# Low parts of tables and packed units subtracted from a copy of the value in PSUM

## What was changed

ScalarE writes a copy of the whole value into PSUM banks that stand empty at that time, and VectorE subtracts the high part (SBUF) from that copy in place of the value in SBUF. A table's copy takes both gram banks; the packed units' copy takes half of its elements in gram bank 1 and half in MLP bank 0, so that the copy and the subtraction each become two instructions. New waits keep the banks apart: a table's copy waits for the subtraction of the table before, and TensorE waits for the packed subtraction ahead of M0's dense products (before: behind them) and ahead of the gram round 1. The split of the last group, the dense features, hidden1 and the weights stay as they are.

```diff
+        table_copy = gram_ps[0:HOT_P, :, :].rearrange("p a b -> p (a b)").rearrange("p (j d) -> p j d", d=P)
+
+        def half_of(at):
+
+            return at.rearrange("p (s c q) -> p s c q", s=BLOCK // 2, c=CHUNKS)
+
+        HALF_PACKED = BLOCK // 2 * CHUNKS * GROUP_BLOCKS
+        packed_copy = [half_of(gram_ps[0:UNIT_P, 1, 0:HALF_PACKED]), half_of(mlp_ps[0:UNIT_P, 0, 0:HALF_PACKED])]
+        packed_half = [slice(0, BLOCK // 2), slice(BLOCK // 2, BLOCK)]
...
             def units_upper(g, landing=packed_raw):
 
                 act.wait_ge(units_packed, 16 * (g + 1))
+                act.wait_ge(mlp_copied, MLP_USES * g + 1)
+                for copy, s in zip(packed_copy, packed_half):
+                    nc.scalar.copy(copy, landing[:, s])
                 nc.scalar.copy(packed_hi[:, :, :, :], landing).then_inc(units_hi, 1)
...
                 act.wait_ge(raw_loaded[k], 16 * 2)
+                if k == 0:
+
+                    act.wait_ge(banks_zeroed, 1)
+                else:
+
+                    act.wait_ge(lo_split, k)
+                nc.scalar.copy(table_copy, raw_tables[k])
                 nc.scalar.copy(table_hi[:, k], raw_tables[k]).then_inc(hi_split, 1)
...
             def split_lo(k):
                 dve.wait_ge(hi_split, k + 1)
-                lower(raw_tables[k], table_hi[:, k], table_lo[:, k]).then_inc(lo_split, 1)
+                lower(table_copy, table_hi[:, k], table_lo[:, k]).then_inc(lo_split, 1)
...
-            def units_lower(g, landing=packed_raw):
+            def units_lower(g):
 
                 dve.wait_ge(units_hi, g + 1)
-                lower(landing, packed_hi[:, :, :, :], packed_lo[:, :, :, :]).then_inc(units_lo, 1)
+                for copy, s in zip(packed_copy, packed_half):
+                    last = lower(copy, packed_hi[:, s], packed_lo[:, s])
+                last.then_inc(units_lo, 1)
...
                     pe.wait_ge(early_copied, ROUNDS * g + r - 1)
+                if r == 1 and not first:
+
+                    pe.wait_ge(units_lo, g)
...
                         pe.wait_ge(dense_split_lo, g + 1)
+                        pe.wait_ge(units_lo, g + 1)
                     three_products(out, (w1d_hi[:, h], w1d_lo[:, h]), (dense_hi[:, :, :], dense_lo[:, :, :]), True, False)
-                    if m == 0:
-
-                        pe.wait_ge(units_lo, g + 1)
```

## The program it belongs to

```python
e = jnp.stack([tbl_0[ids[:, 0]], ..., tbl_25[ids[:, 25]]], axis=1)          # 2048 x 26 x 128
combined = jnp.concatenate([dense[:, None, :], e], axis=1)                  # 2048 x 27 x 128
interactions = jnp.einsum('bnd,bmd->bnm', combined, combined)
z = jnp.concatenate([dense, interactions[:, _TRIU_I, _TRIU_J]], axis=1)
h = jnp.concatenate([z, dense], axis=1)
h = jnp.maximum(h @ W_top1 + b_top1, 0.0)                                   # 512
h = jnp.maximum(h @ W_top2 + b_top2, 0.0)                                   # 256
y = h @ W_top3                                                              # 2048 x 1
```

## Where the time went without the edit

| | |
|---|---|
| time, median of 3 runs | 390.28 us (389.74 to 390.9) |
| the profiled execution | 388.04 us, span 386.1 us, mean granted TensorE clock 0.973 |
| busy: PE, PEld | 334.1 us (87%), 298.8 us (77%) |
| busy: POOL (GpSimd) | 270.2 us (70%) |
| busy: DVE (VectorE), ACT (ScalarE) | 259.6 us (67%), 183.5 us (48%) |
| subtractions of the nine tables (DVE, 125x1024) | 1.2 us each |
| subtractions of the packed units (DVE, 126x768, seven) | 1.18 us each |
| chain that ended last | PE 64%, POOL 10%, issue 7%, DVE 7%, DMA 7%, ACT 4% |

### Its profile

The page is one execution under the profiler, slowest core; times in us unless marked ns, Lnnn a source line. Parts: engine busy times, 40 slices in busy tenths (PEclk is TensorE's granted clock), DMA queues, the critical chain, the costliest instruction groups (busy, mean ns, idle before and its releaser), DMA issues.

```text
span 386.1 us, 13472 instructions
## 1 busy us (share of the span) xinstructions
PE 334.1 (87%) x6164; PEld 298.8 (77%) x6164; DVE 259.6 (67%) x203; ACT 183.5 (48%) x281; POOL 270.2 (70%) x277
## 2 busy tenths in 40 slices
PE   0967895968999999999999999999999999988747
PEld 0756784858988888978898898888898889867646
DVE  4799687973857876696757876678676777615211
ACT  3453563514545545545464454544554545445414
POOL 6787777777777777777777777777777777775000
PEclk9999998986999999999999999999999999998989
DMA  7991413341123311241124212241124111331020
GB/s 191 247 223 42 129 51 110 115 148 56 51 70 104 93 51 54 70 143 52 56 65 130 65 57 61 72 132 51 56 66 142 51 56 51 104 91 49 3 89 0
DMA packets 19047, 33.28 MB, mean 86 GB/s; under 512 B 5989, under 2 KB 11857, under 8 KB 18992
## 3 DMA queue, kind: packets, MB, share of 16 engines
q0 software_dynamic: 8768, 17.88, 16.6%
q1 hardware_dynamic: 10224, 14.55, 12.8%
HBM read 28.77 MB, written 3.68 MB: 84 GB/s over the span
## 4 chain that ended last, share of the span: by engine, by line
PE 64%; POOL 10%; issue 7%; DVE 7%; DMA 7%; ACT 4%; POOLq 0%; SPq 0%; DVEq 0%
PE hot_ps L659 15%; PE mlp_ps L659 12%; PE gram_ps L689 11%; POOL rows L372 10%; PE transpose_ps L626 7%; PE mlp_ps L695 5%; PE mlp_ps L696 5%; PE mlp_ps L697 4%; PE hot_ids_ps L635 3%; DMA rows<-table,ids_sb 3%; DVE one_hot L523 2%; DVE units L512 2%; PE mlp_ps L732 2%; ACT embed_t L445 1%; DVE packed_lo L534 1%
## 5 line engine op out<-in xcount | busy, mean ns | idle before, releaser
L372 POOL DMA_INDIRECT rows<-table,ids_sb x272 | 269.3, 990 | 83.5 <-issue 80.8
L523 DVE TENSOR_TENSOR one_hot<-hot_ids_ps,row_numbers_sb 125x2048 fp32r<-125x2048 f32 x72 | 165.2, 2297 | 69.1 <-PE hot_ids_ps L635 65.0
L659 PE MATMUL hot_ps<-one_hot,table_hi 125*128 125x256 f32 x320 | 85.6, 303 | 6.5 <-DVE table_lo L534 3.6
L659 PE MATMUL hot_ps<-one_hot,table_lo 125*128 125x256 f32 x320 | 82.0, 292 | 0.0
L659 PEld LDWEIGHTS hot_ps<-one_hot,table_hi 125*128 125x128 f32 x320 | 64.4, 201 | 8.6 <-issue 8.6
L659 PE MATMUL mlp_ps<-one_hot,table_hi 125*128 125x256 f32 x256 | 65.0, 292 | 5.1 <-issue 3.7
L659 PEld LDWEIGHTS hot_ps<-one_hot,table_lo 125*128 125x128 f32 x320 | 64.5, 201 | 0.0
L659 PE MATMUL mlp_ps<-one_hot,table_lo 125*128 125x256 f32 x256 | 62.6, 282 | 0.0
L689 PE MATMUL gram_ps<-embed_t 128*27 128x27 f32 x4096 | 54.4, 196 | 8.9 <-ACT embed_t L445 2.0
L689 PEld LDWEIGHTS gram_ps<-embed_t 128*27 128x27 f32 x4096 | 45.4, 106 | 20.6 <-issue 14.6
L390 ACT COPY embed_t<-transpose_ps 128x512 f32<-128x512 f32 (+1 forms) x48 | 55.0, 1145 | 3.6 <-PE transpose_ps L626 3.2
(11 more groups left out here) (70 smaller groups left out, 394.1 us busy)
## 6 DMA issues: line engine op xcount, KB each, us to landing
rows<-table,ids_sb POOLq DMA_INDIRECT x272, 2.5
embed_t<-table SPq DMA_DIRECT2D x8, 448.0 KB
bounce<-units SPq DMA_DIRECT2D x8, 448.0 KB, 2.7
scratch<-bounce SPq DMA_DIRECT2D x7, 378.0 KB
dense_sb<-dense_t SPq DMA_DIRECT2D x8, 128.0 KB, 2.4
scratch<-w SPq DMA_DIRECT2D x1, 512.0 KB
scratch<-w_units SPq DMA_DIRECT2D x2, 252.0 KB
scratch<-table SPq DMA_DIRECT2D x1, 448.0 KB
```

Source lines behind the costliest of these rows:

```text
L372: nc.gpsimd.indirect_dma_start(rows[:, t2, f - 1, :], None, tables[table], bass.IndirectOffsetOnAxis(ids_sb[:, tile, table:table + 1], 0)) ...
L523: nc.vector.tensor_tensor(one_hot[:, k % RING], ids.to_broadcast([HOT_P, HOT_STEPS, GROUP]), row_numbers_sb[:, :, None].to_broadcast([HOT_ ...
L659: last = nc.tensor.matmul(hot_bank(n), table[:, n, step, :], one_hot[:, k % RING, step, :], start=(step == 0 and table is table_hi), stop= ...
```

## A guess before measuring

It took TensorE's own chain as the bound, with the gathers setting the end by 1.65 us. Terms +5.7 + 0.3 - 1.65 gave +4.3 us, lowered to +3.5: 393.8 us, range 388.4 to 397.0 us.

## Measured

The edit cost 1.4% of the run time.

The changed kernel took 395.85 us (median of ten runs, 392.8 to 397.43) against 390.19 us, a ratio of 1.0142 with a 95% interval of 1.011 to 1.0175: it is 5.7 us slower. The two profiled executions lie further apart than the medians (396.87 us with a span of 394.9 us, and 388.04 us with 386.1 us), so stages are compared by their pace rather than by the end. The ratios leave out executions more than 1.5% above the fastest of their kernel (four of ten in the first experiment, three in the second, one in the fourth, at granted clocks like those of the rest), so a ratio can differ from the medians beside it.

The account below looks back on a forecast made before the run.

Parts of the forecast that it names:

- TensorE's own chain, not the gathers, carries the middle of the kernel: Middle groups: TensorE never waits for gathered rows; only its last transposes, at 356.30 us, waited 1.65 us.
- A gather beside a subtraction with two SBUF inputs loses time, 8.4 us in all: GpSimd's gathers: 5.2 us lost over nine tables, 3.2 us over seven packed subtractions; most returns with one PSUM input.
- Freed gathers give back 1.65 us at the end, no more: Last transposes: of the 8.4 us freed on GpSimd, the end can use only the 1.65 us wait for rows.
- 0.95 us in each of groups 2 to 7, 0.6 for a later packed_lo and 0.36 for the moved dense products: TensorE ahead of each group's first layer: packed_lo some 0.6 us later, dense products behind it another 0.36 us.
- In the table stage the copies mostly hide, 0.3 us: Table stage: VectorE sets the pace and ScalarE's copies mostly hide, adding 0.3 us.
- Part of TensorE's delay is taken up later, so 3.5 us rather than 4.3: Whole kernel: the terms sum to +4.3 us, but later waits may absorb part of TensorE's delay, so +3.5 us.
- the forecast's first term, 5.7 us for the groups: Groups 2 to 7: about 0.95 us more in each, 5.7 us together; in group 1 TensorE arrives late anyway.
- The strongest other way, copies hidden and 388.6 us: ScalarE's copies hidden, TensorE loses nothing, freed gathers return the whole 1.65 us: 388.6 us; chance of faster 0.17.

Follow-up runs that it names:

- the first experiment: Kernel before, with VectorE reading the whole value from PSUM banks into which ScalarE copies nothing: 388.82 us against 390.97, ratio 0.9893.
- the second: Kernel after, with the packed units split as before, so only the tables' part of the change: 390.24 us against 390.97, ratio 0.9948.
- the fourth: Kernel after, with the packed copy's second half in MLP bank 1 and M0's dense products ahead of the wait: 393.11 us against 390.97, ratio 1.0046.

## Afterwards

### Why the prediction was right

The main cause of the measured 5.7 us is TensorE's longer wait ahead of the first layer of each group. ScalarE writes two PSUM copies of the packed units before it casts their high part, and TensorE's dense products now stand behind that wait. With the packed units' part alone the kernel took 395.57 us against 390.97 (ratio 1.0118, 1.0034 to 1.0202); with the tables' part alone 390.24 us (0.9948, 0.9895 to 1.0001).

- *TensorE's own chain, not the gathers, carries the middle of the kernel.* Right. With the subtractions reading PSUM and no copies made, so that the low parts are left out, the gathers took 10.6 us less in sum, and a group still took 42.0 us, against 42.1 before.
- *A gather beside a subtraction with two SBUF inputs loses time, 8.4 us in all, and one input in PSUM gives most of it back.* Right: after the change the gathers took 9.3 us less in sum (269.3 to 260.0).
- *Freed gathers give back 1.65 us at the end, no more.* Not shown. The kernel without copies was 4.2 us faster by the ratio (2.1 to 6.3) and 2.2 us by the medians, less than half of the 10.6 us that GpSimd gained. But in the traces the wait for the last rows is gone without a gain: from group 7's first packed product to the end took 40.9 us before, 41.4 us after, and 41.0 us without copies. There ScalarE's queue took over (TensorE waited 2.12 us for its copy, 1.25 us before), and TensorE's granted clock was lower (0.85 after, 0.88 without copies, 0.92 before). The 1.65 us was the wait in one execution, and single executions of a kernel differ by 2 to 7 us here.
- *0.95 us in each of groups 2 to 7, 0.6 for a later packed_lo and 0.36 for the moved dense products.* Right for groups 2 to 6, in both terms. A group takes 43.0 us after and 42.1 before, 0.91 more. With the dense products put ahead again it takes 42.64 us, so they are 0.36 us; the other 0.64 us, against the 42.0 us of the kernel without copies, is left for the copies. Inside the 0.6 us two errors cancel: the halved subtraction takes 0.16 us less than the whole (1.02 against 1.18), not 0.15 more, and VectorE, which before the change came to it only 0.11 us after the cast had ended, hid less than 0.3 us of the cast's delay of 0.93 us. Group 7 adds 0.4 us, not 0.95.
- *In the table stage the copies mostly hide, 0.3 us.* Too small. VectorE stood idle 1.10 us for one table's high part, because ScalarE, late from copying transposed rows, had to copy that table before it could cast it; the last look-up of the stage starts 1.7 us later (41.36 against 39.62 us), and at 55 us 1.1 us of this is left. With the tables' part alone the kernel was no slower all the same; why is not shown.
- *Part of TensorE's delay is taken up later, so 3.5 us rather than 4.3.* Too low: the measured delay is 5.7 us (4.3 to 6.8). In the traces the parts make some 6.6 us: 4.6 us in groups 2 to 6, 0.4 us in group 7, 1.1 us left of the table stage, and 0.5 us in the stretch behind, where the forecast counted 1.65 us as given back. So delay was taken up only in group 7, and the end and the table stage were mis-sized. These are single executions; the other 2 us between the two profiled spans arose ahead of group 2, for the most part while the layers' weights were loaded, where the kernel with the packed part alone lost as much with nothing changed yet. That the forecast's first term, 5.7 us for the groups, equals the measured total is chance.

The strongest other way, copies hidden and 388.6 us, would have needed TensorE to lose nothing at the first layer; it already waited 0.16 us there before and had nothing to spare.

The Trainium skill states the ground of the gathers' gain (SBUF — State Buffer, section "Who interferes with whom"): VectorE reads a second SBUF input through an interface that it shares with GpSimd, and so contends with a GpSimd instruction that reads SBUF. The traces agree: beside a subtraction with two SBUF inputs a gather, which reads its row numbers from SBUF, took up to 1.78 us, and 0.94 us with one input in PSUM.

### What to carry to other kernels

Taking a contention off an engine pays only as far as that engine ends the chain: look at who waits for it (here 1.65 us, once, at the very end) before spending another engine's time on it. A copy that frees one engine is bought on the engine that makes it; where its next product is the one that the critical engine already waits for (0.16 us here), every tenth of a microsecond shows. And choose the scratch bank so that no ready work must queue behind the new wait: another bank for the same copy was worth 0.36 us in each group.

### What was not expected of the hardware

A copy of 1024 elements by ScalarE into PSUM took 1.02 us, the cast of the same table into SBUF 1.04 us, so its price was that of one more cast. And TensorE's granted clock was low for longer in the last group after the change. The 40 us up to 1.1 us before the end of both profiled spans (PE, PEld, DVE, ACT, POOL busy and instructions, clock, DMA share, GB/s), before and then after:

```profile
345.00:385.00 40.00, 28.75 (x547) 25.42 (x547) 10.21 (x18) 15.52 (x31) 7.55 (x8) 0.91 0.11 36
```

```profile
353.80:393.80 40.00, 29.32 (x547) 26.18 (x546) 10.07 (x17) 15.37 (x31) 0.00 (x0) 0.85 0.07 23
```

A mean of 0.85 against 0.91 is more time at 1.2 GHz, the lower of the clock's two levels. TensorE waited 2.86 us for packed_lo ahead of group 7's first layer after the change and 1.73 us before, but that does not account for it: with the tables' part alone the wait was 1.73 us too, and the clock in this stretch 0.83. How much of the 5.7 us this is wasn't measured by itself.
